# Reordering the fill of a two-stage transformer kernel: weights in three loads, layer norm first, bias product at the row's end

### What is the reference?

```python
x = L0_attn_x                                    # (32, 256, 128) f32
x = x + layernorm(attn(layernorm(x), W_in, b_in, W_out, b_out))
x = x + layernorm(ffn(layernorm(x), ...))        # second sublayer, not touched by the change

def attn(x, W_in, b_in, W_out, b_out):           # 16 heads of 64, causal, rotary positions
    proj = x @ W_in.T + b_in                     # 128 -> 3 * 1024
    q, k, v = heads of the three thirds of proj
    att = softmax(causal(rope(q) @ rope(k).T / 8))
    return (att @ v) @ W_out.T + b_out
```

### What does the change do?

The x of row 0 is loaded first on its queue, then the q/k/v weight as three loads of 128x1024, each with its own semaphore; their split into halves is done in three parts inside step -1. The identity, and the pair of q/k bias and rotation tables, get semaphores of their own, and the tables are issued earlier. In step -1 the q/k projection of a unit comes before its side job (values). The output bias product moves to the end of unit 6 of step -1 and uses `turned_p` instead of `qk_p` and `side_p`.

```diff
@@ -233,7 +236,10 @@
 
         @block.sync
         def _(sp):
-            sp.dma_start(wqkv_sb[:, :], w_qkv).then_inc(wqkv_loaded, 16)
+            def load_weights(part):
+                of = slice(part * FEATS, (part + 1) * FEATS)
+                sp.dma_start(wqkv_sb[:, of], w_qkv[:, of]).then_inc(w_loaded[part], 16)
+
 
             def load_x(row):
 
@@ -258,6 +264,9 @@
                 for u in range(PAIRS):
                     if u == 0 and (b + 2).exists():
                         load_x(b + 2)
+                    if u == 0 and b.static and b.number() == -2:
+                        for part in range(3):
+                            load_weights(part)
                     if u == 0 and b.static and b.number() == -1:
                         second.load(sp)
                     if u == 0 and prev.exists():
@@ -308,15 +317,22 @@
 
         @block.scalar
         def _(act):
-            for dst, src in ((ident[:, :], identity), (bqk_sb[:, :], bias_qk), (mask_f[:, :], masks), (bv_sb[:, :], bias_v),
-                             (bout_sb[:, :], bias_out), (wout_sb[:, :, :], w_out), (turn_sb[:, :, :, :], turns)):
+            act.dma_start(ident[:, :], identity).then_inc(ident_loaded, 16)
+            for dst, src in ((bqk_sb[:, :], bias_qk), (turn_sb[:, :, :, :], turns)):
+                act.dma_start(dst, src).then_inc(first_loaded, 16)
+            for dst, src in ((mask_f[:, :], masks), (bv_sb[:, :], bias_v), (bout_sb[:, :], bias_out), (wout_sb[:, :, :], w_out)):
                 act.dma_start(dst, src).then_inc(const_loaded, 16)
             act.preload_act_table_set("natural_log_exp_and_others")
-            act.wait_ge(wqkv_loaded, 16)
-            act.activation(w_hl[:, HI, :], wqkv_sb[:, :], ACT.Copy).then_inc(w_hi, 1)
-            act.wait_ge(bias_ready, 1)
-            for t in range(TILES):
-                act.activation(ball_sb[:, t, :], side_p[:, 0:D], ACT.Copy).then_inc(const_act, 1)
+
+            def split_high(part):
+                of = slice(part * FEATS, (part + 1) * FEATS)
+                act.wait_ge(w_loaded[part], 16)
+                act.activation(w_hl[:, HI, of], wqkv_sb[:, of], ACT.Copy).then_inc(w_hi, 1)
+
+            def copy_bias():
+                act.wait_ge(bias_ready, 1)
+                for t in range(TILES):
+                    act.activation(ball_sb[:, t, :], turned_p[:, 512:512 + D], ACT.Copy).then_inc(const_act, 1)
 
             def root(mean_var, out_log, out, done, row):
 
@@ -355,10 +371,13 @@
                                               bias=neg_max[u % 4][:, t, h:h + 1], accum_out=sums[u % 4][:, t, h:h + 1])
                 last.then_inc(exp_done, 1)
 
-            act.wait_ge(const_made, 1)
+            act.wait_ge(eps_made, 1)
 
             def step(b):
                 nxt, prev, new = b + 1, b + -1, b + 2
+                if b.static and b.number() == -1:
+                    for part in range(3):
+                        split_high(part)
                 for u in range(PAIRS):
                     row, n = unit(b, u, -2)
                     if row.exists():
@@ -383,21 +402,30 @@
                     if u == 5 and prev.exists():
                         act.wait_ge(out_step, prev.count(6, 4))
                         root(mv_out, ln_out, rstd_out, out_root, prev)
+                    if u == 6 and b.static and b.number() == -1:
+                        copy_bias()
 
             steps(act, step)
 
         @block.vector
         def _(dve):
-            dve.wait_ge(const_loaded, 16 * 7)
+            dve.memset(eps_col[:, :], EPS).then_inc(eps_made, 1)
             dve.memset(ones_row[:, :], 1.0)
-            dve.memset(eps_col[:, :], EPS)
-            dve.tensor_copy(ident_h[:, :], ident[:, :])
-            dve.tensor_copy(mask_sb[:, :], mask_f[:, :]).then_inc(const_made, 1)
-
-            dve.wait_ge(bv_product, 1)
-            dve.tensor_tensor(bsum_sb[:, :], qk_p[0:1, 0:D], bout_sb[:, :], ALU.add).then_inc(bsum_made, 1)
-            dve.wait_ge(w_hi, 1)
-            dve.tensor_tensor(w_hl[:, LO, :], wqkv_sb[:, :], w_hl[:, HI, :].bitcast(F32), ALU.subtract).then_inc(w_lo, 1)
+
+            def split_low(part):
+                of = slice(part * FEATS, (part + 1) * FEATS)
+                dve.wait_ge(w_hi, part + 1)
+                dve.tensor_tensor(w_hl[:, LO, of], wqkv_sb[:, of], w_hl[:, HI, of].bitcast(F32), ALU.subtract).then_inc(w_lo, 1)
+
+            def make_constants():
+                dve.wait_ge(ident_loaded, 16)
+                dve.wait_ge(const_loaded, 16 * 4)
+                dve.tensor_copy(ident_h[:, :], ident[:, :])
+                dve.tensor_copy(mask_sb[:, :], mask_f[:, :]).then_inc(const_made, 1)
+
+            def add_out_bias():
+                dve.wait_ge(bv_product, 1)
+                dve.tensor_tensor(bsum_sb[:, :], turned_p[0:1, 0:D], bout_sb[:, :], ALU.add).then_inc(bsum_made, 1)
 
             def normalise(row):
                 dve.wait_ge(x_loaded[row.parity], row.count_of_parity(16, 16))
@@ -481,14 +509,21 @@
                 dve.tensor_tensor(x_new[row.parity][:, :, :], att[:, :, :], x_res[row.parity][:, :, :],
                                   ALU.add).then_inc(out_step, 1)
 
-            dve.wait_ge(const_act, 2)
-
             def step(b):
                 nxt, prev, new = b + 1, b + -1, b + 2
+                if b.static and b.number() == -1:
+                    dve.wait_ge(first_loaded, 16 * 2)
+                    for part in range(2):
+                        split_low(part)
+                if b.static and b.number() == 0:
+                    dve.wait_ge(const_act, 2)
                 for u in range(PAIRS):
                     row, n = unit(b, u, -1)
                     if (row + 1).exists():
                         turn(row + 1, n)
+                    if u == 1 and b.static and b.number() == -1:
+                        split_low(2)
+                        make_constants()
                     if u in (3, 4) and prev.exists():
                         add_bias(prev, u - 3)
                     if u == 7 and new.exists():
@@ -506,20 +541,23 @@
                         finish(prev)
                     if u == 6 and prev.exists():
                         finish_end(prev)
+                    if u == 6 and b.static and b.number() == -1:
+                        add_out_bias()
 
             steps(dve, step)
 
         @block.tensor
         def _(pe):
 
-            pe.wait_ge(const_loaded, 16 * 7)
-            for p in range(PAIRS):
-                last = pe.matmul(qk_p[0:1, 0:D], bv_sb[:, p:p + 1], wout_sb[:, p, :], start=p == 0, stop=p == PAIRS - 1)
-            last.then_inc(bv_product, 1)
-            pe.wait_ge(bsum_made, 1)
-            pe.matmul(side_p[:, 0:D], ones_row[:, :], bsum_sb[:, :], start=True, stop=True).then_inc(bias_ready, 1)
-            pe.wait_ge(const_act, 2)
-            pe.wait_ge(w_lo, 1)
+            pe.wait_ge(ident_loaded, 16)
+
+            def sum_bias():
+                pe.wait_ge(const_loaded, 16 * 4)
+                for p in range(PAIRS):
+                    last = pe.matmul(turned_p[0:1, 0:D], bv_sb[:, p:p + 1], wout_sb[:, p, :], start=p == 0, stop=p == PAIRS - 1)
+                last.then_inc(bv_product, 1)
+                pe.wait_ge(bsum_made, 1)
+                pe.matmul(turned_p[:, 512:512 + D], ones_row[:, :], bsum_sb[:, :], start=True, stop=True).then_inc(bias_ready, 1)
 
             TERMS = ((HI, HI), (LO, HI), (HI, LO))
 
@@ -617,14 +655,24 @@
                     row, m = unit(b, u, -1)
                     if row.exists():
                         turn_probs(row, m)
+                    first = b.static and b.number() == -1
+                    if first:
+                        if u < 2:
+                            pe.wait_ge(w_lo, u + 1)
+                        project_qk(nxt, u)
+                        if u == 0:
+                            pe.wait_ge(w_lo, 3)
                     job = SIDE_JOB[u]
                     if job and side_row(job, b).exists():
                         wait_side_free(pe, b, u)
                         side_job(job, side_row(job, b))
-                    if nxt.exists():
+                    if nxt.exists() and not first:
                         project_qk(nxt, u)
-
-            pe.wait_ge(const_made, 1)
+                    if u == 6 and b.static and b.number() == -1:
+                        sum_bias()
+                        pe.wait_ge(const_made, 1)
+                        pe.wait_ge(const_act, 2)
+
             steps(pe, step)
 
 
```

More of the change, by code:

```diff
@@ L155, in attention_part @@
         side_p = ps("side_p", [128, 512])
-        wqkv_loaded = sem("wqkv_loaded")
+        w_loaded = [sem(f"w_loaded{i}") for i in range(3)]
+        ident_loaded = sem("ident_loaded")
+        first_loaded = sem("first_loaded")
         const_loaded = sem("const_loaded")
@@ L160, in attention_part @@
         const_act = sem("const_act")
+        eps_made = sem("eps_made")
         w_hi = sem("w_hi")
```

### Where does the old version spend its time?

How to read it: one execution, slowest core, us unless ns; L and a number is a source line. 1 busy time by engine, 2 the same in 40 slices (tenths; PEclk the granted TensorE clock), 3 DMA queues, 4 the chain that set the end, 5 groups by cost and what they waited for, 6 DMA issues and landing times. The chain is left out here.

```text
span 1885.0 us, 50888 instructions
## 1 busy us (share of the span) xinstructions
PE 1755.2 (93%) x17106; PEld 1463.3 (78%) x17106; DVE 1358.8 (72%) x3502; ACT 1152.9 (61%) x3345; POOL 940.9 (50%) x1255
## 2 busy tenths in 40 slices
PE   4999999999999999999999994599999999999997
PEld 3777877877777778778777773488887888888886
DVE  4667677676776676766767753678888888888885
ACT  2777777677677777776776762355554545545552
POOL 1756666666666666666666662134333333433322
PEclk8999999999999999999999996799999999999998
DMA  4323223223222232232232220000000100000000
GB/s 163 76 69 77 74 70 78 67 70 80 65 72 75 69 78 70 70 78 68 69 80 65 73 59 24 19 2 19 18 19 19 35 18 19 18 19 18 18 15 22
DMA packets 104380, 99.78 MB, mean 53 GB/s; under 512 B 20673, under 2 KB 70722, under 8 KB 103874
## 3 DMA queue, kind: packets, MB, share of 16 engines
q1 hardware_dynamic: 103392, 96.79, 20.0%
q10 hardware_dynamic: 866, 1.26, 0.2%
HBM read 22.47 MB, written 8.39 MB: 16 GB/s over the span
## 5 line engine op out<-in xcount | busy, mean ns | idle before, releaser
L437 DVE SCALAR_TENSOR_TENSOR turned_ab<-qk_p,bqk_sb,turn_sb 128x512 f32<-128x512 f32 x512 | 360.4, 745 | 261.5 <-PE qk_p L534 261.1
L286 POOL TENSOR_TENSOR qk<-turned_ab,swapped_b 128x512 f32<-128x512 f32 x256 | 326.2, 1274 | 412.3 <-DMA swapped_b<-turned_ab 350.0
L354 ACT ACTIVATE probs<-scores,neg_max 128x256 f32<-128x256 f32 (+1 forms) x1024 | 414.9, 424 | 5.8 <-DVE neg_max L446 5.7
L340 ACT ACTIVATE probs_T<-turned_p 128x768 f32<-128x768 f32 x256 | 207.9, 812 | 243.7 <-PE turned_p L589 243.7
L446 DVE TENSOR_REDUCE neg_max<-scores 128x2 f32<-128x512 f32 (+1 forms) x512 | 260.5, 550 | 53.2 <-PE scores L578 51.3
L1131 PEld LDWEIGHTS down<-w_sb,mid 128*128 128x128 f32 x2048 | 248.1, 192 | 10.3
L895 ACT ACTIVATE mid<-up 128x512 f32<-128x512 f32 x256 | 149.3, 606 | 168.7 <-PE up L1122 163.6
L1131 PE MATMUL down<-w_sb,mid 128*128 128x128 f32 x2048 | 250.1, 276 | 0.0
L589 PE MATMUL turned_p<-ident,probs 128*128 128x128 f32 x1536 | 222.0, 281 | 26.4 <-ACT heads_T L346 21.2
L534 PE MATMUL qk_p<-x_hl,w_hl 128*128 128x256 f32 x1536 | 234.8, 288 | 6.0 <-DVE turned_ab L437 6.0
L296 POOL TENSOR_SCALAR probs<-probs,inv 128x256 f32<-128x256 f32 x512 | 239.0, 479 | 0.0
(11 more groups left out here) (118 smaller groups left out, 2753.2 us busy)
## 6 DMA issues: line engine op xcount, KB each, us to landing
swapped_b<-turned_ab SPq DMA_DIRECT2D x1024, 64.0 KB, 2.0
x_in<-in_x SPq DMA_DIRECT2D x32, 128.0 KB, 2.2
x_res<-in_x SPq DMA_DIRECT2D x32, 128.0 KB, 2.3
x<-x_new SPq DMA_DIRECT2D x32, 128.0 KB, 1.9
xb<-x SPq DMA_DIRECT2D x16, 256.0 KB, 3.6
xr<-x SPq DMA_DIRECT2D x16, 256.0 KB, 3.1
out<-fin SPq DMA_DIRECT2D x64, 64.0 KB, 1.8
w_sb<-in_w SPq DMA_DIRECT2D x2, 1024.0 KB, 8.1
```

The lines of the kernel that those rows point to most:

```text
L286: pool.tensor_tensor(qk[row.parity][:, side, 2 * j:2 * j + 2, :], turned_ab[n % 4][:, 0, :, :], swapped_b[n % 4][:, :, :], ALU.add).then_i ...
L340: act.activation(probs_T[u % 2][:, :], turned_p[:, 0:2 * KEYS], ACT.Copy).then_inc(probsT_copied, 1)
L354: last = act.activation(probs[u % 4][:, h, at:at + keys], scores[u % 2][:, h, at:at + keys], ACT.Exp, bias=neg_max[u % 4][:, t, h:h + 1], ...
L437: last = dve.scalar_tensor_tensor(out=turned_ab[n % 4][:, :, c, :], in0=part, scalar=bqk_sb[:, col:col + 1], in1=turn_sb[:, side, :, :], o ...
```

### How long did it take before?

| | |
|---|---|
| median of 3 runs | 1887.74 us (1887.0 to 1888.32) |
| profiled execution | 1887.07 us, its span 1885.0 us |
| TensorE matmul, busy | 1755.2 us, 93% of the span |
| VectorE, busy | 1358.8 us, 72% |
| ScalarE, busy | 1152.9 us, 61% |
| GpSimd, busy | 940.9 us, 50% |
| TensorE busy in the first slice of 40 (47 us) | 4 tenths, 9 in nearly all the others |

### What did the forecast say?

It took ScalarE to limit the early fill and TensorE to bound the rows after the first; 11.0 us gained less 5.0 given back is 6.0 us, from 1887.7 to about 1881.5 us, range 1878.0 to 1885.0.

### Did it help?

The kernel needs nearly the same time, 0.47% less.

| | before | changed |
|---|---|---|
| median, 6 runs each | 1886.33 us (1884.1 to 1888.32) | 1877.41 us (1873.11 to 1882.34) |
| profiled execution, its span | 1887.07 us, 1885.0 us | 1882.34 us, 1880.5 us |

The ratio is 0.9953, with a 95% interval from 0.9935 to 0.9971: 8.9 us, or 5.5 to 12.3 us. The profiled execution is the slowest of the six, so its span (4.5 us less) does not stand for the median.

What follows compares the result with a forecast made beforehand.

Steps and rivals of the forecast that it cites:

- this projection would start 11.0 us earlier: First row's second q/k projection: start near 16.5 us instead of 27.51, a gain of 11.0 us.
- from the root to both halves of x: First row's layer norm: root, x_norm, transposes and both halves of x take about 2.5 us, x ready near 9.
- the projections would then go on at the same pace: First row after the second projection: each projection waits for the turn before it, as now, at unchanged pace.
- the bias product at the row's end would give back 5 us: Unit 6 of the first row: PE stands still for the bias chain and VectorE's next turn queues; charged 5 us.
- the chain's 4.8 us: Bias product, VectorE's addition, broadcast and ScalarE's copy: 12.30 to 17.1 in the before rows, about 4.8 us.
- what the fill gains reaches the end: Rows after the first: bound by TensorE and repeating unchanged, so the first row's gain reaches the end almost whole.
- the lower clock might hold through the row and eat the gain: First row: PE's clock stays at 0.50, weights land 3 us late, end about 1889; slower by over 0.2% given 0.05.

Runs made afterwards that it cites:

- the changed kernel's second trace: Trace from running the changed kernel again with no edit, beside the kernel before; that set's median was 1875.33 us, ratio 0.9945 to the kernel before.

### Why the forecast had the mechanism right and the size too small

Forecast were 6.0 us, to 1881.5 with a range down to 1878.0; measured were 8.9 us, to 1877.41. (The kernel before measured 1886.3 and not the 1887.7 that the forecast started from, which is 1.4 of the 4.1 us between the two times.) The main cause of the gain is that the first row no longer waits: its second q/k projection starts at 16.2 us instead of 27.5. Its layer norm starts at 3.4 us instead of 19.3, because its x is loaded at the head of the queue and because the constants, the bias product and the low half of the whole weight no longer stand before it. With x put back behind the weights and nothing else, the second projection started at 21.1 us, so nearly 5 of the 11 us are the place of x. With the weights in one load and one split it started at 18.6. What is left was not taken apart further.

- That this projection would start 11.0 us earlier: right. Two pairs of traces gave 11.3 and 10.9. One term in it was low: from the root to both halves of x it is 2.85 us in the trace before, not 2.5.
- That the projections would then go on at the same pace: 0.9 us too good. From the second to the seventh it took 13.74 us before and 14.61 in the changed kernel's second trace. Both ran partly at the lower clock.
- That the bias product at the row's end would give back 5 us: this is the step that failed; it gave back 1.9. I charged the chain's 4.8 us from the place before the steps, where the product's 16 instructions took 3.45 us; at the end of the row's seventh unit they took 1.91 us. (The profile records a granted clock of 1.00 in both stretches, so why they were slower at the old place stays open.) The step in which PE stands took 5.67 us instead of 2.48, so 3.2 us were given back there. And the row took up 1.3 of them: the transposes of its first probabilities wait for GpSimd, and PE's idle time before them fell from 2.99 to 1.73 us. From the seventh to the twentieth projection it was 53.90 us before and 55.81 changed: 1.9 us are left. The other traces without a stretch at the lower clock after the first scores agree: 55.6 to 56.4 us in five kernels with the same stand, 53.8 and 54.2 in two without it. With the product done twice, 1.76 us of added stand left 1.0 us.
- The sum from rows is then 10.8 less 0.9 less 1.9, 8.0 us, between the two traces that have no stretch at the lower clock after the first scores. That is 2 us more than forecast: the give-back alone makes 3.1 us, and the slower pace and a start 0.2 us short of 11.0 take 1.1 of them away again.
- That what the fill gains reaches the end: right. In the first pair of traces (one of each kernel) the changed kernel is 6.5 us ahead after the sixth row and 6.1 ahead when the 30th row ends, hundreds of microseconds later, and in the second pair 11.3 and 11.5; the second part takes the same time in both kernels (588.3 and 590.0 us before, 589.7 and 588.1 changed).
- That the lower clock might hold through the row and eat the gain: it did not. Two traces of the changed kernel had 10.2 and 6.8 us of it in the first 60 us, those of the kernel before 13.6 and 20.4.
- The range was too narrow besides. It was 7 us wide, and six executions of the changed kernel alone lie between 1873.1 and 1882.3. The executions of one kernel differ by where the clock falls to 0.50: two traces of the changed kernel differ by 6 us in the passage between the two parts alone, with 61 and 41 us at 0.50 there.
- Between the 8.0 us of that pair and the 8.9 and 10.4 us of two timed comparisons (intervals 5.5 to 12.3 and 7 to 14) nothing was settled. The traced ends of the 30th row, a mean of 1112.5 us in two traces before and 1103.7 in two after, give 8.8. With eight matmuls that nobody reads added to both kernels, the twentieth projection is 7.7 us earlier in the changed one.

With the product spread over PE's gaps in the same row, the first scores came some 5 us earlier still and the median was 1872.9 us beside 1875.3 for the change as it stands, with overlapping intervals.

### What carries over to other kernels?

Price what moves by the state of the place that it moves to: look there for who waits and how long such instructions take, and don't copy the duration from the old place. A stand of the bounding engine costs only what the next wait on another engine does not take up; follow it to a mark a row or two later before it goes into the sum. And give the range at least the spread that single executions of one kernel show.

### What was not expected of the hardware?

Eight matmuls that nobody reads, 32 instructions ahead of PE's loops, made the kernel before 14 us faster (1871.2 us beside 1885.5), and four made the changed one 16 us faster (1859.1 beside 1875.3, in another group). What went is a pause of 1.2 to 1.8 us in most passes of the second part's loop, inside a group of 128 short matmuls, in which PE waited for nothing that the profile shows. Of 22 us of such idle time in 500 us of the second part, 12 were left, now at another line of the same loop. All six traced kernels with 16 or 32 more PE instructions ahead of the loop lost the pause, all six without them kept it, and neither the data nor the order of work in the loop had changed. That points to the position of the loop in PE's instruction stream; no run moved the loop in another way. The Trainium skill, Runtime: NRT & Kernel Launch, section "Instruction fetch mechanics", says that instructions are refilled in blocks of 256 and that the cost of crossing a block's boundary is mostly hidden. If the pause is such a crossing, here it was not hidden; but no run shows that it is the fetch, only that 16 instructions more ahead of the loop remove it.

At the start the record of the clock and the durations do not agree. The first six 128x256 products of the changed kernel took 1.65 us at a recorded 1.00, as long as later at 0.50; at 1.00 later on they took 0.97. With eight of the extra products run just ahead of them they took 0.98 us, with four 1.65.
